# GroupNorm attention on eight cores: low parts of y taken ahead of the bias products, and a weight chunk requested ahead of two image tiles

**Profile.** One profiled execution on the slowest core, in us unless ns is written; L12 is line 12 of the kernel. 1 busy time (PEld: TensorE's weight loads), 2 busy tenths in 40 slices (PEclk: granted clock), 3 DMA queues, 4 the chain that ended last, 5 costly groups with the idle time before them and its releaser, 6 DMA issues.

```text
span 312.2 us, 3351 instructions; the slowest of 8 cores (308.8 to 312.2 us)
## 1 busy us (share of the span) xinstructions
PE 293.9 (94%) x1265; PEld 239.8 (77%) x1265; DVE 215.6 (69%) x415; ACT 108.6 (35%) x159; POOL 2.3 (1%) x7
## 2 busy tenths in 40 slices
PE   6978789399999999999999999999999999999994
PEld 4766568288888888888888888888888888888883
DVE  2487899963468999999699552112699899973132
ACT  2442724012215945560740022222197347400000
POOL 0001000000000000000100000000000000000000
PEclk9997999889999999999999999999999999999998
DMA  6996303450000000000630450000000000016421
GB/s 172 305 337 197 136 36 132 153 185 0 0 0 2 1 1 2 0 0 0 156 116 0 107 164 0 0 2 0 0 0 2 0 1 1 2 41 177 116 72 67
DMA packets 9232, 20.93 MB, mean 67 GB/s; under 512 B 1024, under 2 KB 1280, under 8 KB 9216
## 3 DMA queue, kind: packets, MB, share of 16 engines
q1 hardware_dynamic: 9216, 20.72, 22.3%
HBM read 16.52 MB, written 4.19 MB: 66 GB/s over the span
## 4 chain that ended last, share of the span: by engine, by line
PE 80%; DVE 10%; DMA 4%; ACT 2%; issue 1%; SPq 1%; POOL 0%; DVEq 0%; ACTq 0%; POOLq 0%
PE bank L354 28%; PE bank L329 28%; PE bank L340 14%; PE bank L300 9%; DMA aux<-w_vp 4%; DVE score L541 2%; DVE stats L493 2%; DVE bank L582 1%; ACT xn_hi L385 1%; PE bank L265 1%; DVE at_lo L468 1%; ACT x_in L381 1%; SPq L153 1%; DVE bank L578 0%; DVE n_lo L468 0%
## 5 line engine op out<-in xcount | busy, mean ns | idle before, releaser
L354 PE MATMUL bank<-at_hi,yz_hi 128*128 128x512 f32 x128 | 50.0, 390 | 0.0
L354 PE MATMUL bank<-at_lo,yz_hi 128*128 128x512 f32 x128 | 49.8, 389 | 0.0
L329 PE MATMUL bank<-xn_hi,yz_hi 128*128 128x512 f32 x128 | 49.8, 389 | 0.0
L329 PE MATMUL bank<-xn_lo,yz_hi 128*128 128x512 f32 x128 | 49.8, 389 | 0.0
L329 PE MATMUL bank<-xn_hi,yz_lo 128*128 128x512 f32 x128 | 49.8, 389 | 0.0
L354 PE MATMUL bank<-at_hi,yz_lo 128*128 128x512 f32 x128 | 49.8, 389 | 0.0
L408 ACT ACTIVATE score<-bank,r_col 128x512 f32<-128x512 f32 x32 | 21.9, 686 | 37.4 <-PE bank L329 32.5
L468 DVE TENSOR_TENSOR at_lo<-score,at_hi 128x512 fp32r<-128x512 f32 (+1 forms) x37 | 27.8, 757 | 8.5 <-ACT at_hi L367 8.5
L300 PE MATMUL bank<-xn_hi,m_hi 128*128 128x512 f32 x64 | 25.9, 405 | 6.2 <-DVE yz_lo L643 4.8
L426 ACT ACTIVATE yz_hi<-bank,u_col 128x512 fp32r<-128x512 f32 x16 | 10.9, 690 | 56.5 <-PE bank L300 56.5
L653 DVE TENSOR_TENSOR bank<-score,bank 128x512 f32<-128x512 f32 x24 | 16.6, 694 | 20.1 <-ACT score L408 19.7
(11 more groups left out here) (84 smaller groups left out, 404.5 us busy)
## 6 DMA issues: line engine op xcount, KB each, us to landing
x_in<-x SPq DMA_DIRECT2D x8, 512.0 KB, 9.9
aux<-x SPq DMA_DIRECT2D x16, 256.0 KB, 4.2
out<-aux SPq DMA_DIRECT2D x15, 256.0 KB, 2.7
score<-w_qk SPq DMA_DIRECT2D x4, 512.0 KB, 8.1
aux<-w_vp SPq DMA_DIRECT2D x3, 512.0 KB, 15.4
score<-wq_t SPq DMA_DIRECT2D x1, 1024.0 KB, 12.8
score<-wk_t SPq DMA_DIRECT2D x1, 1024.0 KB, 5.3
score<-wp SPq DMA_DIRECT2D x1, 1024.0 KB, 5.1
```

Source lines behind the costliest of these rows:

```text
L329: last = pe.matmul(acc(first + S0 + n)[:, :], l, r, start=(k == 0 and m == 0), stop=(k == CT - 1 and m == 2))
L354: last = pe.matmul(acc(first + V0 + n)[:, :], l, r, start=(k == 0 and m == 0), stop=(k == NT - 1 and m == 2))
```

**Starting point.**

- time, median of 3 runs: 314.1 us (313.62 to 331.29)
- the profiled execution: 313.99 us, span 312.2 us on the slowest core
- spans of the 8 cores: 308.8 to 312.2 us
- mean granted TensorE clock of the cores: 0.976 to 0.989
- TensorE matmul busy: 293.9 us, 94%
- VectorE busy: 215.6 us, 69%
- ScalarE busy: 108.6 us, 35%

**Reference program.**

```python
# x: (16, 512, 32, 32); per image b: c=512 channels, n=1024 positions, 8 groups
xg = x.reshape(b, G, c // G, n)
mean = xg.mean(axis=(2, 3), keepdims=True)
var = xg.var(axis=(2, 3), keepdims=True)
xn = ((xg - mean) * jax.lax.rsqrt(var + EPS)).reshape(b, c, n)
xn = xn * gamma[:, None] + beta[:, None]
q = jnp.einsum('oc,bcn->bon', wq, xn) + bq[:, None]
k = jnp.einsum('oc,bcn->bon', wk, xn) + bk[:, None]
v = jnp.einsum('oc,bcn->bon', wv, xn) + bv[:, None]
attn = jax.nn.softmax(jnp.einsum('bci,bcj->bij', q, k) * c ** -0.5, axis=-1)
out = jnp.einsum('bcj,bij->bci', v, attn)
out = jnp.einsum('oc,bcn->bon', wp, out) + bp[:, None]
return x + out.reshape(b, c, h, w)
```

**Modification.** In the DMA queue the load of the second wv and wp chunk (512 KB) comes ahead of the last two tiles of the first image. The ring starts at bank 0 and not at bank 1, so the first four y jobs take the banks of m, and jobs 4 and 5 those of the first two tiles of n. The two group sums stand inside chunk 1 of n, after its first pass, where before they stood behind chunk 0 and behind chunk 1. On VectorE the taking in of the group mean is ahead of the low part of chunk 1, the group variance ahead of the low part of chunk 2, and the first tile of xn_lo ahead of the second tile that VectorE normalises. The w_col and r_const products move behind the first four low parts of y; the key bias of the first image is cut into its two halves with the fifth low part between them, and its ending and the g_col products follow the last low part of y. ScalarE waits for g_col ahead of the fifth score tile, not of the first.

```diff
@@ -103,7 +103,7 @@
         side = (bank[0], bank[RING + 1])
 
         def acc(job):
-            return bank[(job + 1) % RING]
+            return bank[job % RING]
 
         vec_loaded = sem("vec_loaded")
         qk_loaded, vp_loaded = ([sem(f"{w}{k}_loaded") for k in range(CT)] for w in ("qk", "vp"))
@@ -175,9 +175,11 @@
             load_qk(2)
             load_qk(3)
             load_vp(0)
-            for c in range(CT):
-                load_x(0, c)
+            load_x(0, 0)
+            load_x(0, 1)
             load_vp(1)
+            load_x(0, 2)
+            load_x(0, 3)
             load_vp(2)
             sp.wait_ge(qk_lo_ready, 1)
             load_vp(3)
@@ -237,12 +239,12 @@
             def claim(job):
                 if job >= RING:
                     wait_drained(job - RING)
-                elif job < 3:
-                    pe.wait_ge(m_drained, job + 2)
-                elif job < 5:
-                    pe.wait_ge(n_drained, job - 2)
+                elif job == 0:
+                    pe.wait_ge(side_drained, 2)
+                elif job < CT:
+                    pe.wait_ge(m_drained, job + 1)
                 else:
-                    pe.wait_ge(side_drained, 2)
+                    pe.wait_ge(n_drained, job - CT + 1)
 
             def passes(l_hi, l_lo, r_hi, r_lo):
                 return ((l_hi, r_hi), (l_hi, r_lo), (l_lo, r_hi))
@@ -270,6 +272,9 @@
                 if k < CT - 1:
                     for m in range(3):
                         if m == 1:
+                            if first == VP and k == 1:
+                                group_sum(0, 0)
+                                group_sum(0, 1)
                             pe.wait_ge(lo_ready, k + 1)
                         for t in range(CT):
                             weight_step(banks, first, k, t, m)
@@ -288,8 +293,6 @@
                 weight_chunk(m_banks, QK, k, qk_hi_ready, qk_lo_ready, m_filled)
             for k in range(CT):
                 weight_chunk(n_banks, VP, k, vp_hi_ready, vp_lo_ready, n_filled)
-                if k < 2:
-                    group_sum(0, k)
 
             def image(b, more):
                 first = JOBS * b
@@ -426,9 +429,9 @@
                     act.activation(y_hi[:, c, half(h)], acc(first + n)[:, :], ACT.Identity,
                                    bias=u_col[:, c:c + 1]).then_inc(y_hi_ready, 1)
                 act.wait_ge(r_ready, b + 1)
-                if b == 0:
-                    act.wait_ge(vectors_ready, G_DONE)
                 for n in range(NT):
+                    if b == 0 and n == CT:
+                        act.wait_ge(vectors_ready, G_DONE)
                     scores_in(n)
                 exps(0, 0)
                 exps(0, 1)
@@ -568,23 +571,24 @@
                 step_of_fold(dve.transpose(dst.rearrange("p (b s) -> p b s", s=Q),
                                            total[:, 0:BL].unsqueeze(2).to_broadcast([P, BL, Q])))
 
-            def key_bias(nb):
-
-                for h in range(NH):
-                    for c in range(CT):
-                        if h > 0 and c == 0:
-                            dve.wait_ge(fold_step, steps)
-                        if c == 0:
-                            dve.tensor_scalar(r_part[:, :], x_in[:, c, half(h)], w_col[:, c:c + 1], None,
-                                              ALU.mult).then_inc(r_added, 1)
-                        else:
-                            dve.wait_ge(r_added, NH * CT * nb + CT * h + c)
-                            dve.scalar_tensor_tensor(r_part[:, :], x_in[:, c, half(h)], w_col[:, c:c + 1], r_part[:, :],
-                                                     ALU.mult, ALU.add).then_inc(r_added, 1)
-                    dve.wait_ge(r_added, NH * CT * nb + CT * h + CT)
-                    reduce_quads = over_partitions_of_quads(r_part[:, :], ALU.add, h * BL)
-                    dve.wait_ge(fold_step, steps)
-                    reduce_quads()
+
+            def key_bias_half(nb, h):
+                for c in range(CT):
+                    if h > 0 and c == 0:
+                        dve.wait_ge(fold_step, steps)
+                    if c == 0:
+                        dve.tensor_scalar(r_part[:, :], x_in[:, c, half(h)], w_col[:, c:c + 1], None,
+                                          ALU.mult).then_inc(r_added, 1)
+                    else:
+                        dve.wait_ge(r_added, NH * CT * nb + CT * h + c)
+                        dve.scalar_tensor_tensor(r_part[:, :], x_in[:, c, half(h)], w_col[:, c:c + 1], r_part[:, :],
+                                                 ALU.mult, ALU.add).then_inc(r_added, 1)
+                dve.wait_ge(r_added, NH * CT * nb + CT * h + CT)
+                reduce_quads = over_partitions_of_quads(r_part[:, :], ALU.add, h * BL)
+                dve.wait_ge(fold_step, steps)
+                reduce_quads()
+
+            def key_bias_out():
                 over_quads(ALU.add, NH * BL)
                 for q in range(QUADS):
                     done = dve.tensor_scalar(r_col[q * Q:(q + 1) * Q, :],
@@ -610,29 +614,40 @@
             channel_stats(0, 3)
             channel_means_out(0)
             m_in(1)
+            group_mean_in(0)
             vp_lo(1)
-            group_mean_in(0)
+            group_var_in(0)
             m_in(2)
             vp_lo(2)
-            group_var_in(0)
-            m_in(3)
             scale_shift(0)
             dve.wait_ge(norm_step, NORM_STEPS)
-            for c in DVE_NORMALISES:
-                normalise(c)
+            normalise(DVE_NORMALISES[0])
             vp_lo(3)
-            for c in range(CT):
+            m_in(3)
+            split_xn(0, 0)
+            normalise(DVE_NORMALISES[1])
+            for c in range(1, CT):
                 split_xn(0, c)
             for t in range(CT):
                 n_in(t)
             dve.wait_ge(bias_rows_loaded[1], 16)
             gate(wq_t_loaded, 16)
             weight_times_bias(u_col, wq_t_in, bk_row, range(CT))
-            dve.wait_ge(bias_rows_loaded[0], 16)
-            gate(wk_t_loaded, 16)
-            weight_times_bias(w_col, wk_t_in, bq_row, range(CT))
-            dve.tensor_tensor_reduce(out=bq_row, in0=bq_row, in1=bk_row, scale=1.0, scalar=0.0, op0=ALU.mult,
-                                     op1=ALU.add, accum_out=r_const[:, :]).then_inc(vectors_ready, 1)
+
+            def bias_products():
+                dve.wait_ge(bias_rows_loaded[0], 16)
+                gate(wk_t_loaded, 16)
+                weight_times_bias(w_col, wk_t_in, bq_row, range(CT))
+                dve.tensor_tensor_reduce(out=bq_row, in0=bq_row, in1=bk_row, scale=1.0, scalar=0.0, op0=ALU.mult,
+                                         op1=ALU.add, accum_out=r_const[:, :]).then_inc(vectors_ready, 1)
+                dve.wait_ge(vectors_ready, R_CONST_DONE)
+
+            def output_bias():
+                dve.wait_ge(bias_rows_loaded[2], 16)
+                gate(wp_rows_loaded, 16)
+                weight_times_bias(g_part, wp_rows_in, bv_row, range(CT))
+                dve.wait_ge(vectors_ready, G_PART_DONE)
+                dve.tensor_tensor(g_col[:, :], g_part[:, :], bp, ALU.add).then_inc(vectors_ready, 1)
 
             def image(b, more):
                 first = JOBS * b
@@ -705,17 +720,19 @@
                     dve.scalar_tensor_tensor(x_res[w % RES][:, cols], turned[:, cols], g_col[:, n % CT:n % CT + 1],
                                              x_res[w % RES][:, cols], ALU.add, ALU.add).then_inc(out_ready, 1)
 
+                for n in range(CT):
+                    y_in(n)
                 if b == 0:
-                    dve.wait_ge(vectors_ready, R_CONST_DONE)
-                    key_bias(0)
-                for n in range(YJ):
+                    bias_products()
+                    key_bias_half(0, 0)
+                y_in(CT)
+                if b == 0:
+                    key_bias_half(0, 1)
+                for n in range(CT + 1, YJ):
                     y_in(n)
-                    if b == 0 and n == CT - 1:
-                        dve.wait_ge(bias_rows_loaded[2], 16)
-                        gate(wp_rows_loaded, 16)
-                        weight_times_bias(g_part, wp_rows_in, bv_row, range(CT))
-                        dve.wait_ge(vectors_ready, G_PART_DONE)
-                        dve.tensor_tensor(g_col[:, :], g_part[:, :], bp, ALU.add).then_inc(vectors_ready, 1)
+                if b == 0:
+                    key_bias_out()
+                    output_bias()
                 for t in range(1, NT):
                     take_max(0, t)
                     if more and t % 2 == 1:
@@ -771,7 +788,9 @@
                     if c == 1:
                         output(3)
                 if more:
-                    key_bias(b + 1)
+                    for h in range(NH):
+                        key_bias_half(b + 1, h)
+                    key_bias_out()
                 for n in range(CT, VJ - (0 if more else 1)):
```

**Estimate beforehand.** TensorE was taken to bound the kernel, so the scores' start counts: 6.7 us from the y stage plus 2.5 us net from the start make 9.2 us, giving 305.0 us, range 302.0 to 308.5.

**After the run.** Run time went down by 2.9%.

The changed kernel takes 304.53 us (median of 4 runs, 304.13 to 305.48) against 313.95 us: 9.4 us less, ratio 0.9708 with a 95% interval of 0.9675 to 0.9741. The profiled execution took 305.48 us; it was the longest of the four, and its cores span 301.3 to 303.7 us, where those of before spanned 308.8 to 312.2.

What follows compares the result with a forecast made beforehand.

Steps and rivals of the forecast that it cites:

- the y stage: VectorE's low parts first in the y stage: the 4.8 us wait and 1.9 us of low clock go, together 6.7 us.
- wait for VectorE three times: Before the scores start, TensorE was said to wait for VectorE three times, the largest wait being 4.8 us.
- The wait of 4.8 us goes: At the seventh y job: low parts first free the first job's bank more than 5 us before it is wanted.
- The low clock behind the wait, put at 1.9 us: Behind the seventh y job's wait: 24 matmuls took 7.32 us where 5.44 is the full rate; 1.9 us goes.
- The start, put at 2.5 us net: Ahead of the y stage: n_lo wait gone, scale and shift about 2 us earlier, less later chunk 1 matmuls; 2.5 us net.
- the 1.9 us wait for the last low weight chunk: TensorE's wait ahead of y: claimed to shrink, as scale and shift come about 2 us earlier.
- The price, the later second pass of chunk 1: Inside chunk 1 TensorE waits for both sums and the low part; its other eight matmuls start some 1.3 us later.
- The low clock that the prediction expected again at this place: Chunk 1's other eight matmuls, delayed some 1.3 us, were expected again at a low clock; no separate size given.
- The 1.4 us wait for n_lo, put down to the banks: Ahead of the seventh y job's wait: TensorE's 1.4 us wait for n_lo goes by the new bank order.
- No new wait from the displaced work: After y: r_col near 66 us, scores start near 59, six banks carry TensorE until about 75; no new wait.
- The slow case of about 319 us: r_col and maxima so late that the ring fills and TensorE waits twice at lowered clock; slower by over 2%: 0.03.

**Why the prediction was right, and where its terms were off.**

The prediction was 305.0 us and the kernel took 304.53; of a forecast gain of 9.2 us, 9.4 came. The gain is the earlier start of the scores: in the median over the cores the first score matmul runs at 57.48 us and not at 67.12 (on the slowest core at 59.23 and not at 67.74), and behind it every core of both traces needs the same 244.4 to 244.6 us. The main cause is the order of VectorE in the y stage. In the kernel before, TensorE needed for the seventh y job the bank of the first, and that bank's low part stood on VectorE behind the w_col products and the whole key bias. With this order changed alone, the cores at the full clock (mean granted clock above 0.96) span 303.9 us instead of 311.2, 7.3 us less, and the 4.8 us wait of TensorE is gone while all its other waits remain. That the total came within 0.2 us is in part luck: the y stage was put at 6.7 us and gave 7.3, the start at 2.5 and gave 2.1 on top of it (301.8 for 303.9 us).

One reading was wrong: TensorE was said to wait for VectorE three times before the scores. On the slowest core of the kernel before it does so six times, once for 2.7 us for the first group sum. That wait was left out, and in the changed kernel the waits for the two group sums come to 4.1 us.

**The wait of 4.8 us goes.** Right. The low parts of the first four y jobs now begin at 47.29 us, 0.7 us behind their high parts, and the 96 matmuls of y run in 21.76 us without a gap. The Trainium skill says in "PSUM — Partial Sum Buffer", Engine vs sequencer instructions, that VectorE's queue is strict FIFO; the trace of before agrees, since the low part waited until 59.78 us behind 14 us of other work though its input was there at about 49.

**The low clock behind the wait, put at 1.9 us.** Right as a cause and nearly in size. In the kernel before, the granted clock was 0.66 from 60 to 65 us, a mixture of the two levels of 1.2 and 2.4 GHz, after TensorE had stood for 4.8 us. With 21 matmuls of no use in the place of the wait, and VectorE's order as before, the granted clock was 1.00 in that stretch, the 24 matmuls behind it took 5.73 to 5.78 us on the eight cores instead of 7.05 to 8.61 (7.32 on the slowest), and the cores spanned 2.5 us less. "TensorE: Matmul & The Clock Gate" of the Trainium skill, Wait — 56ns, not 53.3ns?, puts 426.7 ns between the starts of 512-column matmuls on the cold array; behind the wait they started 0.42 to 0.43 us apart in the trace of before, which agrees. By these 24 matmuls the term is 1.6 us on the slowest core and 2.0 us in the median; where the rest of the 2.5 us comes from is not shown.

**The start, put at 2.5 us net.** Nearly right in total, with its parts off. The second group sum comes earlier, as said: at 25.4 instead of 28.1 us in the median over the cores. With the scale and shift 1.7 us sooner in the median, the 1.9 us wait for the last low weight chunk vanishes. The price, the later second pass of chunk 1, was put at 1.3 us; it is 1.2 us in the median (26.55 for 25.32 us) and 1.6 us between the slowest cores of the two traces. There the gain ahead of y is therefore nothing (first y matmul at 37.47 us for 37.58), while the median core gains 1.8 us (35.72 for 37.55). The low clock that the prediction expected again at this place costs the slowest core more than the delay: its 32 matmuls ahead of y take 9.89 us, at a granted clock of 0.66 from 26 to 36 us, where 32 at the pace of y take 7.25. (In the kernel before, 8 matmuls in this place took 3.51 us, 1.7 over that pace.) With the sums put back into their old places, and VectorE's order there with them, y starts at 37.86 us in the median and the kernel takes 307.41 us, against 314.28 for the kernel before beside it: ratio 0.978 (0.9764 to 0.9795) where the whole change has 0.9708 (0.9675 to 0.9741).

**The 1.4 us wait for n_lo, put down to the banks.** Right only in part. With the old banks put back into the changed kernel, two of eight cores waited 2.1 and 2.3 us for n_lo, three 0.2 to 0.4 us and three not at all. Of the two cores at the full clock one waited 2.3 us and one not at all. The wait depends on when TensorE arrives, and this on its clock: the two began the second pass of chunk 1 within 0.02 us, but the one that had waited 2.1 us for the group sum before went on at a granted clock of 0.63 from 24 to 30 us and came to y 2.9 us later. In the trace of before only two of the eight cores had the wait. Over the cores at the full clock the old banks cost about 1 us (302.85 us for 301.8).

**No new wait from the displaced work.** Right. r_col was expected near 66 us and ended at 66.9; TensorE wants the bank of the first score tile again only at about 75.7, and has no wait from 27.75 to 95 us. The slow case of about 319 us came without a sum, and no run bears on it.

**The load order**, for which the prediction had no term of its own, cannot be told from nothing. With the four image tiles ahead of the chunk again the ratio is 0.9733 (0.9717 to 0.9749), and y starts at 35.85 us for 35.72. TensorE then waits 2.7 us for the chunk instead of for the sum.

**The two parts as a sum.** The prediction added them, and within about 1 us they do add up. By the spans the start alone, with the old order in the y stage, gains 1.1 us and the y order alone 7.3, 8.4 us in all for 9.4 together. By the first score matmul it is 2.1 and 8.0 us (65.03 and 59.14 us for 67.12), 10.1 in all for 9.6 together. So these runs do not show that the parts help or hinder each other. With the start alone TensorE waits 5.0 to 6.0 us for VectorE's low part instead of 4.8, so some of what it wins is waited longer; but the wait ends at 57.4 us instead of 59.2 in the median, as the new start brings VectorE forward too.

**What to carry to other kernels.**

On an engine that works in program order, put what frees a bank or a buffer of the bounding engine ahead of work that nobody wants yet, and check by a ring's depth how long the displaced work may take. A wait of the bounding engine can cost more than its length, by the low clock behind it (here 2.0 us behind 4.8); matmuls of no use in its place tell the two apart. A gain ahead of a wait that another engine ends counts as far as it brings that engine forward too, so read when that engine comes to the awaited work, and not only when the waiting one arrives.

**What the runs showed of the hardware that I had not expected.**

The eight cores run the same program, yet they start y between 35.13 and 37.47 us in one execution of the changed kernel, and which wait a core has differs with it. Their spans differ by the same amount (301.3 to 303.7 us), and the time is that of the slowest, so a saving seen on one core's trace can be 2 us off for another. The low clock also came behind shorter waits, and it accounts for part of such spreads: the 32 matmuls ahead of y took 8.8 to 10.2 us on the eight cores of the changed kernel, where 7.25 is their time at the pace of y. With the old bank order put back, two cores at the same point of the chunk at 26.26 us reached y at 33.6 and 36.5 us, the later one behind a wait of 2.1 us for the group sum. On core 2 of the kernel before, matmuls of the last weight chunk went from 0.39 to 0.63 us at 35.8 us, after a wait of 2.02 us that ended at 34.32.

```profile
34.32 0.47 PE L265 MATMUL bank<-at_hi 128*128 128x512 f32 x1 [2.02 <-DVE at_lo L468]
...
35.55 0.45 PE L265 MATMUL bank<-at_lo,at_hi 128*128 128x512 f32 x1
35.80 0.63 PE L265 MATMUL bank<-at_hi 128*128 128x512 f32 x1
```
